# A four-branch expert layer on eight cores: four hidden chunks of the first shared expert as plain float32 products instead of two

## The chip, the cores and the metric

The kernel runs on all 8 cores of one Trainium2 chip, one program per core, each on its own eighth of the batch, with no exchange between the cores. The metric is the device time in microseconds of the slowest core. Three executions of the kernel before took 91.65, 91.67 and 102.19 us; their median is 91.67 us.

## What is computed

Each of 64 sequences (64 tokens of 256 numbers) goes through two shared experts and one expert of five that its label picks; all three are two-layer networks with a ReLU. A gate made from the first tokens weighs the three results, and the input is added.

```python
def _dense(x, wi_, wo_):
    return jax.nn.relu(x @ wi_) @ wo_
s0 = _dense(x, swi[0], swo[0])        # first shared expert: 256 -> 1024 -> 256
s1 = _dense(x, swi[1], swo[1])        # second shared expert
h = jax.nn.relu(jnp.einsum('bsd,bdf->bsf', x, wi[type_label]))
eo = jnp.einsum('bsf,bfd->bsd', h, wo[type_label])
gate_in = jnp.concatenate([eo[:, 0], s0[:, 0], s1[:, 0]], axis=-1)
w = jax.nn.softmax(jax.nn.relu(gate_in @ g1) @ g2, axis=-1)
return eo * w[:, 0] + s0 * w[:, 1] + s1 * w[:, 2]     # x is added to it
```

All of it is in float32. A core has 8 sequences, that is 512 tokens.

## The kernel before

**Two ways to a float32 product.** A *plain* product gives TensorE the float32 operands as they are (L449); the trace shows each such matmul as two records. A *split* product cuts each operand into an upper part (a copy to the type fp32r, made by ScalarE: `upper`, L574, for weights, L599 for x, `relu_A` through L544 for the hidden values) and the rest (a subtraction on VectorE: `lower`, L683, for weights, L775 for x, `low_A` through L666 for the hidden values), and adds three fp32r matmuls: upper by upper, upper by lower, lower by upper (L314). Each of these is one record.

**The first expert (A).** Its 1024 hidden features are 8 chunks of 128; the contraction over 256 inputs is two halves c=0 and c=1 (`DC` = 2). Chunk f is computed in PSUM bank `hid[f % 4]`, 128 features by 512 tokens. The first `PLAIN` = 2 chunks are plain, with the half c outermost (L443 to L451): both chunks for c=0, then both for c=1. The other 6 are split (`hidden_A`), six matmuls each. Each chunk is then taken by `relu_A` and `low_A`, and its bank is free for chunk f+4 (`hid_free`). Behind the eight chunks, TensorE runs the second layer (`project_A`, L333 and L335), then the label's experts ("twins" with 64 tokens and "duos" with 128) and the second expert (B), in one written order. All engines run orders written out by hand; semaphores join them.

**Loads.** SyncE's queue issues x and the weights. The first weights come in pieces bounded by `WIA_ENDS`: half 0 of the plain chunks, half 1 of the plain chunks, and three pieces of 512 columns for the split ones, each with its own semaphore. `PIECES` lists what is split, and `w_lo_done` counts the pieces finished. The label's experts are fetched by indirect DMAs from GpSimd (`gather`), once VectorE has worked out the rows (`row_of`, L734). A warm-up matmul on ones (L442) stands at the head of TensorE's order.

Of the kernel before, what the change touches and what calls it, by code (L numbers as in the profile page):

```python
# [14 lines left out]
P = 128  # L15
# [5 lines left out]
DC, FC = D // P, F // P  # L21
WCOL = DC * F
K3 = 1 + NSH
H = WCOL // 2
Q = H // 2
# [8 lines left out]
UNIT_PLACE = (4, 0, 2, 6)  # L34
PT = 2 * S

PLAIN = 2
LAG = 4
BLOCKS = TOK // P
GROUP = 32  # L40
# [44 lines left out]

WIA_ENDS = (0, PLAIN * P, 2 * PLAIN * P, H, H + Q, WCOL)


def wiA_col(f, c):

    return (c * PLAIN + f) * P if f < PLAIN else (f * DC + c) * P


def build(nc):
# [14 lines left out]
    with ctx:  # L111
# [6 lines left out]
        def sem(name):  # L118
            return ctx.enter_context(nc.semaphore(name))
# [3 lines left out]
        raw_A, raw_B = (raw[0], raw[1]), (raw[3], raw[7])  # L123
# [4 lines left out]
        home = [(w[:, 0, :], w[:, 1, :]) for w in both]  # L128
# [36 lines left out]
        job_bank = [bank(f"job_bank{i}") for i in range(2)]  # L165

        x_loaded = [sem(f"x_loaded{c}") for c in range(DC)]
        wiA_loaded, woA_loaded = [sem(f"wiA_loaded{i}") for i in range(5)], [sem(f"woA_loaded{i}") for i in range(2)]
        wB_loaded = [sem("wiB_loaded"), sem("woB_loaded")]
        gathered = [[sem(f"wi{j}_gathered"), sem(f"wo{j}_gathered")] for j in range(JOBS)]  # L170
        meta_loaded, g_loaded, eye_loaded = sem("meta_loaded"), sem("g_loaded"), sem("eye_loaded")
# [3 lines left out]
        w_hi_done, w_lo_done = sem("w_hi_done"), sem("w_lo_done")  # L175
# [13 lines left out]
        block = ctx.enter_context(nc.Block())  # L189


        PIECES = [(raw_A[0], *home[0], a, b) for a, b in zip(WIA_ENDS[2:-1], WIA_ENDS[3:])]
        for src, to in ((raw_A[1], home[1]), (raw_job[0][1], home[0]), (raw_job[1][1], home[1]), (raw_B[0], home[2]), (raw_B[1], home[0])):
            PIECES += [(src, *to, 0, H), (src, *to, H, WCOL)]
        A_WI, (A_WO, DUO1_WO, DUO2_WO, B_WI, B_WO) = 0, range(3, len(PIECES), 2)

        def block_of(w, a, b):

            return w[P * a:P * b].rearrange("(p n) -> p n", p=P)
# [10 lines left out]
        def batch_at(eng, place):  # L210

            return eng.value_load(batch_of[0:1, place:place + 1], min_val=0, max_val=B - 1)

        def by_batch(a, b):
            return a[:, :, :].rearrange("p c (t b) -> p c t b", b=B)[:, :, :, bass.ds(b, 1)].rearrange("p c t o -> p c (t o)")

        @block.sync
        def _(sp):
            def load_wiA(i):
                a, b = WIA_ENDS[i:i + 2]  # L220
                sp.dma_start(raw_A[0][:, a:b], block_of(swi_in[0], a, b)).then_inc(wiA_loaded[i], 16)

            for c in range(DC):
                sp.dma_start(x_raw[:, c, :], x_in[c]).then_inc(x_loaded[c], 16)
                load_wiA(c)
            load_wiA(2)
            load_wiA(3)
            load_wiA(4)
            for i in range(2):
                sp.dma_start(raw_A[1][:, i * H:(i + 1) * H], block_of(swo_in[0], i * H, (i + 1) * H)).then_inc(woA_loaded[i], 16)  # L230
            sp.dma_start(eye[:, :], eye_in).then_inc(eye_loaded, 16)
            sp.dma_start(fold[:, :], fold_in).then_inc(g_loaded, 16)


            sp.wait_ge(gathered[1][1], 16)
            sp.wait_ge(hid_full, T1_KEEP + 2)
            sp.dma_start(raw_B[0][:, :], block_of(swi_in[1], 0, WCOL)).then_inc(wB_loaded[0], 16)

            sp.wait_ge(gathered[4][1], 16)
            sp.wait_ge(w_lo_done, DUO1_WO + 2)  # L240
            sp.dma_start(raw_B[1][:, :], block_of(swo_in[1], 0, WCOL)).then_inc(wB_loaded[1], 16)
            sp.dma_start(g1_sb[:, :, :], g1_in.rearrange("p (j n) -> p j n", n=D)).then_inc(g_loaded, 16)
            sp.dma_start(g2_sb[:, :, :], g2_in.rearrange("p (m k) -> p m k", k=K3)).then_inc(g_loaded, 16)

            sp.wait_ge(hid_full, T2_KEEP + 2)
            sp.dma_start(x_tok, xt_in).then_inc(xt_loaded, 16)
            for u in range(4):
                sp.wait_ge(e_written[u], 16)
            sp.dma_start(e_out[:, :, :], e_rows.rearrange("(k p) d -> p k d", p=P)).then_inc(e_loaded, 16)
            for k in (2, 3):  # L250
                sp.wait_ge(out_done, 1 + k)
                sp.dma_start(out[k], acc[:, k, :]).then_inc(stored, 16)
            sp.wait_ge(stored, 16 * 3)

        @block.gpsimd
        def _(pool):
            pool.memset(ones[:, :], 1.0).then_inc(ones_done, 1)

            def gather(j, i):
                w = (wi_in, wo_in)[i]  # L260
                pool.indirect_dma_start(raw_job[j][i][:, :], None, w, bass.IndirectOffsetOnAxis(row_of[:, j:j + 1], 0)  # L261
                                        ).then_inc(gathered[j][i], 16)

            pool.wait_ge(rows_named, 1)
            for i in range(2):
                for j in UNIT_JOBS[TWINS1]:
                    gather(j, i)
            gather(0, 0)
            gather(0, 1)
            gather(1, 0)  # L270


            pool.wait_ge(x_loaded[0], 16)
            pool.wait_ge(x_loaded[1], 16)
            pool.wait_ge(placed, 1)
            for place in (0, 1, 2, 3, 6, 7):
                pool.tensor_copy(xs_raw[:, :, place * S:(place + 1) * S], by_batch(x_raw, batch_at(pool, place))).then_inc(xs_rest_done, 1)


            pool.wait_ge(hid_full, PLAIN)  # L280
            pool.wait_ge(w_lo_done, A_WI + 3)
            gather(1, 1)

            pool.wait_ge(w_lo_done, A_WO + 2)
            gather(4, 0)

            pool.wait_ge(hid_full, T1_KEEP + 2)
            gather(5, 0)

            pool.wait_ge(unit_done, TWINS1 + 1)  # L290
            gather(4, 1)
            gather(5, 1)


            pool.wait_ge(e_rows_named, 1)
            for u in range(4):
                pool.wait_ge(unit_copied, u + 1)
                to = bass.IndirectOffsetOnAxis(row_to[:, UNIT_PLACE[u] // 2:UNIT_PLACE[u] // 2 + 1], 0)
                pool.indirect_dma_start(e_rows, to, unit_out[u % 2][:, :], None).then_inc(e_written[u], 16)  # L299

        @block.tensor
        def _(pe):
# [14 lines left out]

            def hidden_A(f):
                pe.wait_ge(x_lo_done, DC)
                pe.wait_ge(w_lo_done, A_WI + f // 2)  # L320
                hidden_split(f, f * DC * P, *home[0], 0, TOK)

            def hidden_B(f):
# [119 lines left out]

            for c in range(DC):
                pe.wait_ge(x_loaded[c], 16)
                pe.wait_ge(wiA_loaded[c], 16)
                for f in range(PLAIN):
                    o = wiA_col(f, c)
                    mm = pe.matmul(hid[f][:, :], raw_A[0][:, o:o + P], x_raw[:, c, :], start=(c == 0), stop=(c == DC - 1),  # L449
                                   skip_group_check=True)  # L450
                    if c == DC - 1:  # L451
                        mm.then_inc(hid_full, 1)
            for f in range(PLAIN, FC):
                hidden_A(f)
# [85 lines left out]
        def _(act):  # L540
            def take(q, to, frm, how=ACT.Relu):

                act.wait_ge(hid_full, q + 1)
                act.activation(to, frm, how).then_inc(hid_taken, 1)  # L544

            def relu_A(f):
                take(f, h_hi[:, f, :], hid[f % HIDS][:, :])
# [24 lines left out]
            def upper(k):  # L572
                src, hi, _, a, b = PIECES[k]
                act.activation(hi[:, a:b], src[:, a:b], ACT.Copy).then_inc(w_hi_done, 1)  # L574
# [22 lines left out]
            for c in range(DC):  # L597
                act.wait_ge(x_loaded[c], 16)
                act.activation(x_hi[:, c], x_raw[:, c], ACT.Copy).then_inc(x_hi_done, 1)  # L599
            for i in range(3):  # L600
                act.wait_ge(wiA_loaded[2 + i], 16)
                upper(A_WI + i)
            for f in range(4):
                relu_A(f)
            act.wait_ge(woA_loaded[0], 16)
            upper(A_WO)
            relu_A(4)
# [55 lines left out]
        def _(dve):  # L663
# [5 lines left out]
            def low_A(f):  # L669
                low(f, h_lo[:, f, :], h_hi[:, f, :], hid[f % HIDS][:, :])  # L670
# [9 lines left out]
            def lower(k):  # L680
                src, hi, lo, a, b = PIECES[k]
                dve.wait_ge(w_hi_done, k + 1)
                dve.tensor_tensor(lo[:, a:b], src[:, a:b], hi[:, a:b].bitcast(F32), ALU.subtract).then_inc(w_lo_done, 1)  # L683
# [89 lines left out]
            for c in range(DC):  # L773
                dve.wait_ge(x_hi_done, c + 1)
                dve.tensor_tensor(x_lo[:, c], x_raw[:, c], x_hi[:, c].bitcast(F32), ALU.subtract).then_inc(x_lo_done, 1)  # L775
            for i in range(3):
                lower(A_WI + i)
            for f in range(4):
                low_A(f)
            lower(A_WO)  # L780
            low_A(4)
            rank_batches()
# [110 lines left out]
```

## Time and profile before

| | us |
|---|---|
| median of three runs | 91.67 |
| the profiled execution's own time | 91.2 |
| its span on the slowest core (core 7) | 89.3 |
| spans of the eight cores | 87.5 to 89.3 |
| TensorE busy on core 7 | 83.0 (93% of the span) |
| VectorE, ScalarE, GpSimd busy | 42.4, 34.8, 20.8 |
| first plain matmul to the end of the plain stage | 4.49 to 10.79 |

A row of a timeline gives the start in us from the span's first instruction, the duration in us (of all that are merged in it, with xN), the engine, the line of the kernel, the operation, output<-inputs and shapes. PE is TensorE's matmuls, PEld its weight loads, which run ahead of the matmul they belong to. Matmul records overlap by the pipeline's depth, so the price of one in a stream is the distance between starts, not the duration of the record. The chain of waits tells the same time without overlap.

### The profile page before, as it was taken

How to read it: one execution, taken by the hardware profiler on the slowest of the kernel's cores; microseconds unless marked ns; L12 is line 12 of the kernel's file. 1: busy time of each engine (PE TensorE's matmuls, PEld its weight loads, DVE VectorE, ACT ScalarE, POOL GpSimd, SP SyncE). 2: the span in 40 equal slices, each digit the busy share in tenths (PEclk: the TensorE clock that was granted, in tenths of full speed). 3: DMA queues.
4: the chain of work that ended last, by engine and by line, in shares of the span. 5: the costliest groups of instructions: out<-in, count | busy, mean ns of one | idle time of the engine just before them, and what ended most of it. 6: DMA issues, size and time to landing. Idle time of an engine off the chain costs nothing.

```text
span 89.3 us, 1289 instructions; the slowest of 8 cores (87.5 to 89.3 us)
## 1 busy us (share of the span) xinstructions
PE 83.0 (93%) x488; PEld 62.2 (70%) x488; DVE 42.4 (47%) x83; ACT 34.8 (39%) x59; POOL 20.8 (23%) x27
## 2 busy tenths in 40 slices
PE   5399999999999999999999999999999999999930
PEld 2052588888734989759988358865888899689920
DVE  0188696999300001781387306758163541109930
ACT  4404769563014403752393353965434221030000
POOL 1005777708682100007505200400400000000000
PEclk9999999999999999999999999999999999999997
DMA  2969999999999999999999999981027000000052
GB/s 17 267 175 315 324 316 366 345 316 341 319 352 338 334 338 352 349 367 327 338 345 327 367 367 380 282 301 40 4 59 231 0 0 0 0 0 7 0 187 48
DMA packets 5462, 20.40 MB, mean 229 GB/s; under 512 B 976, under 2 KB 2384, under 8 KB 3664
## 3 DMA queue, kind: packets, MB, share of 16 engines
q0 software_dynamic: 1920, 13.11, 42.4%
q1 hardware_dynamic: 3120, 6.89, 25.0%
q10 hardware_dynamic: 416, 0.32, 1.2%
q8 instruction: 4, 0.07, 0.3%
q14 instruction: 2, 0.02, 0.0%
HBM read 19.27 MB, written 1.05 MB: 228 GB/s over the span
## 4 chain that ended last, share of the span: by engine, by line
PE 91%; DMA 4%; DVE 1%; issue 0%; SPq 0%
PE hid L314 22%; PE hid L370 8%; PE job_bank L435 8%; PE hid L408 8%; PE hid L449 7%; PE out_bank L354 7%; PE job_bank L354 7%; PE job_bank L386 4%; PE out_bank L333 4%; PE job_bank L333 4%; DMA raw<-swi_in 4%; PE job_bank L388 2%; PE job_bank L335 2%; PE out_bank L335 2%; PE hid L420 2%; PE job_bank L500 1%
## 5 line engine op out<-in xcount | busy, mean ns | idle before, releaser
L314 PE MATMUL hid<-x_hi,home 128*128 128x512 f32 x56 | 19.2, 404 | 0.0
L683 DVE TENSOR_TENSOR home<-raw,home 128x1024 fp32r<-128x1024 f32 (+1 forms) x13 | 14.2, 1101 | 6.5 <-ACT home L574 6.4
L666 DVE SCALAR_TENSOR_TENSOR h_lo<-hid,h_hi 128x512 fp32r<-128x512 f32 x18 | 12.1, 688 | 9.7 <-ACT h_hi L544 7.9
L544 ACT ACTIVATE h_hi<-hid 128x512 fp32r<-128x512 f32 x18 | 10.6, 596 | 11.8 <-PE hid L314 8.9
L574 ACT ACTIVATE home<-raw 128x1024 fp32r<-128x1024 f32 (+1 forms) x13 | 12.1, 954 | 1.7 <-DMA raw<-swi_in 1.7
L314 PEld LDWEIGHTS hid<-x_hi,home 128*128 128x128 f32 x56 | 10.5, 188 | 2.7 <-issue 0.6
L314 PE MATMUL hid<-x_lo,home 128*128 128x512 f32 x28 | 11.0, 392 | 0.0
L261 POOL DMA_INDIRECT raw<-wi_in,row_of x6 | 6.7, 1120 | 9.6 <-DVE row_of L734 6.7
L261 POOL DMA_INDIRECT raw<-wo_in,row_of x6 | 5.8, 974 | 12.5 <-PE job_bank L435 11.1
L299 POOL DMA_INDIRECT e_rows<-unit_out,row_to x4 | 4.7, 1162 | 16.8 <-DVE unit_out L767 10.7
L370 PE MATMUL hid<-xs_raw,raw 128*128 128x128 f32 x64 | 7.7, 276 | 0.0
L370 PEld LDWEIGHTS hid<-xs_raw,raw 128*128 128x128 f32 x64 | 7.4, 192 | 0.5 <-issue 0.4
L449 PE MATMUL hid<-x_raw,raw 128*128 128x512 f32 x8 | 6.3, 957 | 1.4 <-DMA raw<-swi_in 1.4
L435 PE MATMUL job_bank<-raw,h_plain 128*64 128x256 f32 x64 | 7.3, 382 | 0.0
L408 PE MATMUL hid<-raw,xs_raw 128*64 128x512 f32 x32 | 7.3, 598 | 0.0
L354 PE MATMUL out_bank<-home,h_hi 128*128 128x256 f32 x32 | 7.1, 291 | 0.0
L449 PEld LDWEIGHTS hid<-x_raw,raw 128*128 128x128 f32 x8 | 2.3, 307 | 6.1 <-DMA x_raw<-x_in 3.7
L791 DVE TENSOR_TENSOR s_out<-job_bank,s_out 128x256 f32<-128x256 f32 x2 | 0.8, 420 | 12.1 <-ACT s_out L623 12.1
L435 PEld LDWEIGHTS job_bank<-raw,h_plain 128*64 128x64 f32 x64 | 4.4, 137 | 2.5 <-issue 0.4
L333 PE MATMUL out_bank<-home,h_hi 128*128 128x512 f32 x16 | 6.1, 407 | 0.0
L314 PEld LDWEIGHTS hid<-x_lo,home 128*128 128x128 f32 x28 | 5.3, 189 | 1.1 <-issue 0.2
L333 PE MATMUL job_bank<-home,h_hi 128*128 128x512 f32 x16 | 6.0, 397 | 0.0
(100 smaller groups left out, 116.5 us busy)
## 6 DMA issues: line engine op xcount, KB each, us to landing
raw<-swo_in SPq DMA_DIRECT2D x2, 512.0 KB
raw<-swi_in SPq DMA_DIRECT2D x1, 1024.0 KB, 10.8
raw<-swo_in SPq DMA_DIRECT2D x1, 1024.0 KB, 6.9
raw<-swi_in SPq DMA_DIRECT2D x3, 256.0 KB, 6.2
g_sb<-g_in SPq DMA_DIRECT2D x1, 768.0 KB
x_raw<-x_in SPq DMA_DIRECT2D x2, 256.0 KB, 4.2
xs_raw<-xt_in SPq DMA_DIRECT2D x1, 512.0 KB, 9.0
e_out<-e_rows SPq DMA_DIRECT2D x1, 512.0 KB, 3.7
```

The source lines that it names most:

```text
L261: pool.indirect_dma_start(raw_job[j][i][:, :], None, w, bass.IndirectOffsetOnAxis(row_of[:, j:j + 1], 0)).then_inc(gathered[j][i], 16)
L314: mm = pe.matmul(hid[q % HIDS][:, 0:n], w[:, o:o + P], x[:, c, x0:x0 + n], start=(c == 0 and i == 0), stop=(c == DC - 1 and i == 2))
L333: pe.matmul(A_to[k][:, :].rearrange("p (i d) -> p i d", d=D), h_hi[:, f, t], both[1][:, :, f * D:(f + 1) * D], start=(f == 0), stop=False, ...
L354: mm = pe.matmul(B_to[k], h[:, f, k * P:(k + 1) * P], w[:, f * D:(f + 1) * D], start=(f == 0 and i == 0), stop=(f == FC - 1 and i == 2))
L370: mm = pe.matmul(hid[q % HIDS][:, g * PT:(g + 1) * PT], raw_job[j][0][:, o:o + P], xs_raw[:, c, x0:x0 + PT], start=(g == 0 and c == 0), st ...
L408: mm = pe.matmul(to[i * S:(i + 1) * S], xs_raw[:, c, x0:x0 + S], w[:, half, c], start=(c == 0), stop=(c == DC - 1), skip_group_check=True)
L435: mm = pe.matmul(unit_bank(u)[i * S:(i + 1) * S, 0:D], h_plain[:, f, i * S:(i + 1) * S], raw_job[j][1][:, f * D:(f + 1) * D], start=(f == ...
L449: mm = pe.matmul(hid[f][:, :], raw_A[0][:, o:o + P], x_raw[:, c, :], start=(c == 0), stop=(c == DC - 1), skip_group_check=True)
L544: act.activation(to, frm, how).then_inc(hid_taken, 1)
L574: act.activation(hi[:, a:b], src[:, a:b], ACT.Copy).then_inc(w_hi_done, 1)
L666: dve.scalar_tensor_tensor(out=to, in0=frm, scalar=0.0, in1=upper_part.bitcast(F32), op0=ALU.max, op1=ALU.subtract).then_inc(h_lo_done, 1)
L683: dve.tensor_tensor(lo[:, a:b], src[:, a:b], hi[:, a:b].bitcast(F32), ALU.subtract).then_inc(w_lo_done, 1)
```

## The change

`PLAIN` goes from 2 to 4: chunks 0 to 3 of the first expert are plain, chunks 4 to 7 split. The plain stage is still half by half: four chunks for c=0, four for c=1. The weights of these four come in four pieces of 256 columns, each with two chunks of one half, and TensorE waits for a piece every second chunk. Of the split weights two pieces of 512 columns remain. ScalarE and VectorE make the upper and lower part of two pieces instead of three, and turn to the first hidden chunk between the two. Nothing behind the first expert's hidden chunks is changed.

```diff
-PLAIN = 2
+PLAIN = 4
...
-WIA_ENDS = (0, PLAIN * P, 2 * PLAIN * P, H, H + Q, WCOL)
+EARLY = 2 * DC
+WIA_ENDS = (*range(0, H, H // EARLY), H, H + Q, WCOL)
...
             for c in range(DC):
                 sp.dma_start(x_raw[:, c, :], x_in[c]).then_inc(x_loaded[c], 16)
-                load_wiA(c)
-            load_wiA(2)
-            load_wiA(3)
-            load_wiA(4)
+                load_wiA(2 * c)
+                load_wiA(2 * c + 1)
+            load_wiA(EARLY)
+            load_wiA(EARLY + 1)
...
             pool.wait_ge(hid_full, PLAIN)
-            pool.wait_ge(w_lo_done, A_WI + 3)
+            pool.wait_ge(w_lo_done, A_WI + 2)
             gather(1, 1)
...
             def hidden_A(f):
                 pe.wait_ge(x_lo_done, DC)
-                pe.wait_ge(w_lo_done, A_WI + f // 2)
+                pe.wait_ge(w_lo_done, A_WI + 1 + (f - PLAIN) // 2)
...
             for c in range(DC):
                 pe.wait_ge(x_loaded[c], 16)
-                pe.wait_ge(wiA_loaded[c], 16)
                 for f in range(PLAIN):
+                    if f % 2 == 0:
+                        pe.wait_ge(wiA_loaded[2 * c + f // 2], 16)
...
-            for i in range(3):
-                act.wait_ge(wiA_loaded[2 + i], 16)
-                upper(A_WI + i)
-            for f in range(4):
-                relu_A(f)
+            act.wait_ge(wiA_loaded[EARLY], 16)
+            upper(A_WI)
+            relu_A(0)
+            act.wait_ge(wiA_loaded[EARLY + 1], 16)
+            upper(A_WI + 1)
+            relu_A(1)
+            relu_A(2)
+            relu_A(3)
...
-            for i in range(3):
-                lower(A_WI + i)
-            for f in range(4):
-                low_A(f)
+            lower(A_WI)
+            low_A(0)
+            lower(A_WI + 1)
+            low_A(1)
+            low_A(2)
+            low_A(3)
```

How it moves TensorE's order: the head of the program, before. L449 are the plain products, L314 the split ones; hid0 to hid3 are the banks of the chunks.

```order
L442 MATMUL hid3<-ones 128x512 [waits ones_done]
L449 MATMUL hid0<-x_raw,raw0 128x512 [waits wiA_loaded0,x_loaded0]
L449 MATMUL hid1<-x_raw,raw0 128x512
L449 MATMUL hid0<-x_raw,raw0 128x512 [waits wiA_loaded1,x_loaded1]
L449 MATMUL hid1<-x_raw,raw0 128x512
L314 MATMUL hid2<-x_hi,home0 128x512 [waits w_lo_done,x_lo_done]
L314 MATMUL hid2<-x_lo,home0 128x512
L314 MATMUL hid2<-x_hi,home0 128x512 x2
L314 MATMUL hid2<-x_lo,home0 128x512
L314 MATMUL hid2<-x_hi,home0 128x512
```

And the same place now (L451 are the plain products, L315 the split ones).

```order
L451 MATMUL hid0<-x_raw,raw0 128x512 [waits wiA_loaded0,x_loaded0]
L451 MATMUL hid1<-x_raw,raw0 128x512
L451 MATMUL hid2<-x_raw,raw0 128x512 [waits wiA_loaded1]
L451 MATMUL hid3<-x_raw,raw0 128x512
L451 MATMUL hid0<-x_raw,raw0 128x512 [waits wiA_loaded2,x_loaded1]
L451 MATMUL hid1<-x_raw,raw0 128x512
L451 MATMUL hid2<-x_raw,raw0 128x512 [waits wiA_loaded3]
L451 MATMUL hid3<-x_raw,raw0 128x512
L315 MATMUL hid0<-x_hi,home0 128x512 [waits hid_taken,h_lo_done,w_lo_done,x_lo_done]
L315 MATMUL hid0<-x_lo,home0 128x512
```

Four plain matmuls (two chunks by two halves) have come in ahead of the half c=1 and behind it, and the twelve split ones of hid2 and hid3 are gone; the first split chunk is now one that waits for its bank.

ScalarE's order from the second half of x to the eighth chunk, before (L574 is `upper`, L544 `relu_A`):

```order
L599 ACTIVATE x_hi<-x_raw 128x512 [waits x_loaded1]
L574 ACTIVATE home0<-raw0 128x512 [waits wiA_loaded2]
L574 ACTIVATE home0<-raw0 128x512 [waits wiA_loaded3]
L574 ACTIVATE home0<-raw0 128x512 [waits wiA_loaded4]
L544 ACTIVATE h_hi<-hid0 128x512 [waits hid_full]
L544 ACTIVATE h_hi<-hid1 128x512 [waits hid_full]
L544 ACTIVATE h_hi<-hid2 128x512 [waits hid_full]
L544 ACTIVATE h_hi<-hid3 128x512 [waits hid_full]
L574 ACTIVATE home1<-raw1 128x1024 [waits woA_loaded0]
```

And now:

```order
L601 ACTIVATE x_hi<-x_raw 128x512 [waits x_loaded1]
L576 ACTIVATE home0<-raw0 128x512 [waits wiA_loaded4]
L546 ACTIVATE h_hi<-hid0 128x512 [waits hid_full]
L576 ACTIVATE home0<-raw0 128x512 [waits wiA_loaded5]
L546 ACTIVATE h_hi<-hid1 128x512 [waits hid_full]
L546 ACTIVATE h_hi<-hid2 128x512 [waits hid_full]
L546 ACTIVATE h_hi<-hid3 128x512 [waits hid_full]
L576 ACTIVATE home1<-raw1 128x1024 [waits woA_loaded0]
```

One weight piece is gone, and the second of the two that are left stands behind the first hidden chunk; VectorE's order has moved in the same way.

## Rows read from the trace of the kernel before

**Rows 1.** Spans and mean granted TensorE clock: the earliest-starting core and the slowest

```profile
core 4: 87.7 us, clock 0.994
...
core 7: 89.3 us, clock 0.995
```

**Rows 2.** The page: TensorE's busy time, and the engines' shares of the chain

```profile
PE 83.0 (93%) x488; PEld 62.2 (70%) x488; DVE 42.4 (47%) x83; ACT 34.8 (39%) x59; POOL 20.8 (23%) x27
...
PE 91%; DMA 4%; DVE 1%; issue 0%; SPq 0%
```

**Rows 3.** The chain of waits on core 7: start, us, what

```profile
1.18 3.18 DMA raw<-swi_in
...
4.49 6.29 PE hid L449 x8
10.79 8.19 PE hid L314 x36
18.97 0.23 PE out_bank L333
...
24.61 3.58 PE hid L408 x16
...
79.68 5.86 PE job_bank L354 x48
```

**Rows 4.** Timeline of the weight loads on core 7, plain stage and first split chunk

```profile
6.33 0.33 PEld L449 LDWEIGHTS hid<-x_raw,raw 128*128 128x128 f32 x1 [0.52 <-issue]
...
8.89 0.33 PEld L449 LDWEIGHTS hid<-x_raw,raw 128*128 128x128 f32 x1 [0.52 <-issue]
9.75 0.21 PEld L449 LDWEIGHTS hid<-x_raw,raw 128*128 128x128 f32 x1 [0.52 <-issue]
10.20 0.19 PEld L314 LDWEIGHTS hid<-x_hi,home 128*128 128x128 f32 x1 [0.24 <-issue]
```

**Rows 5.** Windows, core 7: stretch, busy (count) by engine, granted clock, DMA

```profile
4.40:7.90 3.50, 3.41 (x4) 1.46 (x5) 3.05 (x15) 0.83 (x2) 0.21 (x1) 1.00 0.82 218
```

**Rows 6.** Timeline of the weight loads on core 5

```profile
9.65 0.19 PEld L449 LDWEIGHTS hid<-x_raw,raw 128*128 128x128 f32 x1 [0.49 <-issue]
10.08 0.19 PEld L449 LDWEIGHTS hid<-x_raw,raw 128*128 128x128 f32 x1 [0.24 <-issue]
10.51 0.19 PEld L314 LDWEIGHTS hid<-x_hi,home 128*128 128x128 f32 x1 [0.24 <-issue]
```

**Rows 7.** Timeline of the weight loads on core 4

```profile
4.01 0.50 PEld L449 LDWEIGHTS hid<-x_raw,raw 128*128 128x128 f32 x2 [2.51 <-DMA x_raw<-x_in]
...
7.77 0.47 PEld L449 LDWEIGHTS hid<-x_raw,raw 128*128 128x128 f32 x2 [1.54 <-DMA x_raw<-x_in]
8.47 0.19 PEld L449 LDWEIGHTS hid<-x_raw,raw 128*128 128x128 f32 x1 [0.24 <-issue]
```

**Rows 8.** Timeline of the weight loads on core 1

```profile
5.01 0.50 PEld L449 LDWEIGHTS hid<-x_raw,raw 128*128 128x128 f32 x2 [3.50 <-DMA x_raw<-x_in]
...
10.29 0.34 PEld L449 LDWEIGHTS hid<-x_raw,raw 128*128 128x128 f32 x1 [0.52 <-issue]
```

**Rows 9.** Timeline of ScalarE on core 7: weight parts, first hidden chunks, gathered x

```profile
10.48 0.63 ACT L574 ACTIVATE home<-raw 128x512 fp32r<-128x512 f32 x1 [0.39 <-DMA raw<-swi_in]
11.02 1.79 ACT L544 ACTIVATE h_hi<-hid 128x512 fp32r<-128x512 f32 x3
...
14.06 1.05 ACT L574 ACTIVATE home<-raw 128x1024 fp32r<-128x1024 f32 x1
...
20.84 0.82 ACT L616 ACTIVATE xs_raw<-x_raw 128x128 f32 x2 [1.23 <-issue]
```

**Rows 10.** Timeline of VectorE on core 7: lower parts of weights and of a chunk

```profile
11.14 0.69 DVE L683 TENSOR_TENSOR home<-raw,home 128x512 fp32r<-128x512 f32 x1 [0.33 <-ACT home L574]
...
15.15 1.23 DVE L683 TENSOR_TENSOR home<-raw,home 128x1024 fp32r<-128x1024 f32 x1 [0.26 <-ACT home L574]
16.29 0.68 DVE L666 SCALAR_TENSOR_TENSOR h_lo<-hid,h_hi 128x512 fp32r<-128x512 f32 x1
```

More of the change, by code:

```diff
@@ L167, in build @@
         x_loaded = [sem(f"x_loaded{c}") for c in range(DC)]
-        wiA_loaded, woA_loaded = [sem(f"wiA_loaded{i}") for i in range(5)], [sem(f"woA_loaded{i}") for i in range(2)]
+        wiA_loaded, woA_loaded = [sem(f"wiA_loaded{i}") for i in range(EARLY + 2)], [sem(f"woA_loaded{i}") for i in range(2)]
         wB_loaded = [sem("wiB_loaded"), sem("woB_loaded")]
@@ L189, in build @@
         block = ctx.enter_context(nc.Block())
-        PIECES = [(raw_A[0], *home[0], a, b) for a, b in zip(WIA_ENDS[2:-1], WIA_ENDS[3:])]
+        PIECES = [(raw_A[0], *home[0], a, b) for a, b in zip(WIA_ENDS[EARLY:-1], WIA_ENDS[EARLY + 1:])]
         for src, to in ((raw_A[1], home[1]), (raw_job[0][1], home[0]), (raw_job[1][1], home[1]), (raw_B[0], home[2]), (raw_B[1], home[0])):
             PIECES += [(src, *to, 0, H), (src, *to, H, WCOL)]
-        A_WI, (A_WO, DUO1_WO, DUO2_WO, B_WI, B_WO) = 0, range(3, len(PIECES), 2)
+        A_WI, (A_WO, DUO1_WO, DUO2_WO, B_WI, B_WO) = 0, range(2, len(PIECES), 2)
         def block_of(w, a, b):
@@ L866 @@
     swi = laid_in(L0_cond_swi)
-    n = WIA_ENDS[2]
+    n = PLAIN * DC * P
     early = swi[0, :, 0:n].reshape(P, PLAIN, DC, P).transpose(0, 2, 1, 3).reshape(P, n)
```

## The prediction, made before the changed kernel was run

> **What bounds the kernel now.** I read the spans of the cores first: they lie close together and the granted clock is near full on each [rows 1], so the program is judged on one core, 7. The page then says that TensorE is busy for 93% of the span and carries 91% of the chain that ended last [rows 2]. That share is an average, so I followed the chain in order of time [rows 3]. It starts with a transfer: TensorE sits until the first weight piece has landed, issued at 1.18 us, and starts the plain products at 4.49 us. From there the chain is one TensorE group after the other down to the last projection at 79.68 us, with no wait worth a tenth of a microsecond. Whatever adds TensorE time behind 4.49 us is paid in full, whatever removes it is gained in full, and work taken from ScalarE, VectorE or a queue is worth nothing as such.
>
> The chain also prices the two stages that the change trades. The plain stage is 8 records in 6.29 us, the split stage 36 records in 8.19 us, that is 0.2275 us each [rows 3]. The plain records hide two prices. On core 7 the weight loads of the plain stage take 0.33 us while TensorE is slow and 0.19 to 0.21 us from 9.75 us on; the distance between two starts is 0.86 us in the first part (8.89 to 9.75) [rows 4]. Core 5 shows the fast price: starts at 9.65, 10.08 and 10.51 us, 0.43 us apart, with loads of 0.19 us [rows 6]. So a plain record costs 0.86 us while the array runs at its lower level (1.2 GHz) and 0.43 us at the upper (2.4 GHz). The granted clock reads 1.00 in both [rows 5]; the loads' durations tell the level, that column does not. The first fast load comes 5.3 us after the first plain matmul on core 7, about 4.4 us on cores 4 and 5 (4.01 to 8.47 on core 4 [rows 7]), and core 1 is still slow 5.3 us after its start (5.01 to 10.29) [rows 8].
>
> **The change, part by part.** *Plain products added.* Two chunks by two halves are 4 matmuls, 8 records. Which price do they pay? They start at the same moment as before, since the two transfers that the first one waits for keep their place at the head of SyncE's queue, and TensorE is kept busy from then on in both kernels. Let the clock rise at the same moment. Then as much work is done before the rise as before, and every added record pushes work that runs behind the rise: the price is the fast one, 8 x 0.43 = 3.44 us. If the rise comes 5.3 us after the start, 6 records are slow and 10 fast, and the plain stage ends at about 14.1 us.
>
> *Split products removed.* Two chunks by six matmuls, 12 x 0.2275 = 2.73 us, all on the chain [rows 3]. The price is again the fast one.
>
> The sum on TensorE is 3.44 - 2.73 = **+0.71 us**. At the same level a plain matmul is 0.86 us and the three split ones that stand for it 0.68 us; the change buys the slower kind four times.
>
> A row of the Trainium skill gives another ratio. Its page "FP8 and Floating Point Precision", section "TensorE Precision Notes", says that true float32 takes four passes through the array. With a pass priced as one of the split records, the ratio would be four to three: 16 passes added, 12 removed, an estimate of 4 x 0.2275 = +0.91 us. The starts of core 5 make two passes 0.43 us and not 0.455, so I keep 0.71.
>
> *The wait for the second half of x.* On core 4 the fifth plain record's load is at 7.77 us; four slow records from 4.01 us end at 4.01 + 4 x 0.86 = 7.45 us, so about 0.3 us goes to that wait [rows 7]. With eight records in the half c=0 it is hidden: the half lasts over 5 us. The added piece ahead of x's second half is half as long as it, so it can't delay it by as much. But core 4 is 1.6 us shorter than core 7 [rows 1]; on core 7 four slow records reach from 4.49 to 7.9 us without a gap (3.41 busy of the 3.41 us that are left of that window) [rows 5]. Credit on the slowest core: 0, with 0.3 us as its upper bound.
>
> *The second weight piece, new wait.* TensorE needs it after four records, at 7.9 us. It has the place in the queue that x's second half had, is half as long, and x's second half was there at 7.77 us at the latest. Cost 0; upper bound 0.3 us (core 4's wait), on an early core.
>
> *Banks.* The first split chunk (f=4) now goes into hid0. Its last plain record ends 6 fast records before the stage's end: 14.1 - 2.6 = 11.5 us. ScalarE takes 0.60 (three in 1.79) [rows 9] and VectorE 0.68 [rows 10], so the bank is free at about 12.8 us, 1.3 us before it is wanted. Chunk 5 wants hid1 at 15.4 us; it is full at 12.4 and free by 13.8. Both hide; if that cover went, each 0.1 us of lateness would be paid once.
>
> *Weight parts.* The first split piece is not in doubt (the last of the three was taken at 10.48 us before [rows 9], and the first is wanted at 14.1 now). The second is now behind `relu_A(0)`: ScalarE 12.1 to 12.7, VectorE (0.69) to about 13.5 us, wanted by chunk 6 at 14.1 + 2.73 = 16.8 us. The first half of the output weights is behind `relu_A(3)`: 14.1 + 0.6 + 1.05 + 1.23 = 17.0 us, wanted at 18.97 + 0.71 = 19.7 us [rows 3, 9, 10]. All hidden, by 2.7 us or more. The piece taken off ScalarE (0.63) and VectorE (0.69) is worth 0, neither is waited for.
>
> *The rest of VectorE's order.* `low_A(4)` ends about 0.8 us later, so the places are named and x is gathered 0.8 us later; ScalarE's gathered part ends at 21.66 + 0.8 = 22.5 us, and TensorE wants it at 24.61 + 0.71 = 25.3 us [rows 3, 9]. GpSimd's later gather moves with it, behind transfers that are already queued. Cost 0.
>
> The rest of the program is the same and shifts by the same 0.71 us. Against the profiled execution this is 91.2 + 0.71 = 91.9 us; the median of the runs shown is 0.47 us above that execution, so I put it on the median: 91.67 + 0.71 = **92.4 us**.
>
> **Rivals.** *(a) No difference, 91.7 us.* The rise of the clock comes earlier and gives the 0.71 us back. Each microsecond that the rise moves is worth half a microsecond, since a record is 0.86 on one side and 0.43 on the other: it would have to come 1.4 us earlier on the slowest core, at 3.9 us after the start. For it: the lags of cores 4 and 5 (4.4) are nearly that, the slowest core's 5.3 is at the long end, and the change removes the gap on early cores. Against it: the change fills no gap on core 7, so nothing makes its lag shorter but chance. To pass 2% on the fast side the rise would have to come 5.1 us earlier, before 4.49 us + 0.2: all but excluded. The Trainium skill ("TensorE: Matmul & The Clock Gate", section "Part 1: The HAM clock gate") has the slow level as the default that activity releases; by that rule a denser start could only help, and it speaks for (a) and not for (c).
>
> *(b) Equal passes, 92.6 us.* The plain record behind the rise costs 0.455 instead of 0.43 us: 91.67 + 0.91. Against it are two distances of core 5 to the hundredth; for it only that these are two.
>
> *(c) Slower by over 2%, 93.5 us and more.* The rise comes later. It needs 1.83 us in all, 1.12 beyond my sum, so 2.2 us of delay: a lag of 7.5 us on the slowest core, against 5.3 there and 5.3 or more on core 1. The place would be the half c=0, if TensorE stood still at 7.9 us for the second weight piece or at the turn to c=1. From that point the slow level would go on through the second half, and some eight records would cost 0.86. The small packets of these pieces speak for it; that nothing was late by more than 0.3 us on any core that I read speaks against.
>
> *(d)* The change does what its text says: TensorE's order shows eight plain matmuls and four split chunks. I see no way for it not to.
>
> **How the numbers follow.** The forecast has 0.72, with its own range 92.0 to 92.9: the 0.3 us of x's wait below, (b) and executions' scatter (0.3%, 0.28 us) above. (a), between 91.4 and 92.0, has 0.16; (b) 0.06, inside the range; (c) 0.04; faster by over 2% (below 89.8) 0.02, with nothing in the trace for it. 2% is about what a measurement of this kernel tells from no change. That gives 0.02 faster, 0.94 the same, 0.04 slower. The range for 8 in 10 takes the forecast, (b) and half of (a), and room above for a rise up to 1.5 us late: 91.6 to 93.2 us.
>
> **What would show it.** Chain of waits: a plain group of 16 records in 9.4 to 10.2 us, a split group of 24 in 5.46 us, and from the first projection to the end the same 66.6 us as before. Weight loads: 5 to 7 slow distances of 0.86 us, the rest 0.43. No wait of TensorE between the plain and the split group. It would be wrong if plain distances behind the rise were not 0.43, if the first projection did not start at 19.7 us on a core that started at 4.5 us with a lag of 5.3, or if a bank, a weight part or a label's transfer stood in the chain.

## The result, and the profile after

| | kernel before | changed kernel |
|---|---|---|
| median of 22 executions each, us | 91.5 | 92.3 |
| ratio of the undisturbed executions, 95% interval | 1 | 1.0057 (1.0036 to 1.0078) |
| profiled execution, its span (slowest core), us | 91.2, 89.3 | 91.7, 89.6 |

The change costs 0.57%, 0.52 us (0.33 to 0.71) of 91.5 us, clear of noise and far inside 2%. The forecast was 92.4 us, +0.71. One of the 22 executions before and nine of the changed kernel took over 101 us, with cores at a granted clock of 0.84; the ratio leaves them out (the medians without them are 91.5 and 92.0 us), and cores are called undisturbed below when their granted clock is over 0.985.

The page of the changed kernel: TensorE's busy time and the chain's shares, to be set beside [rows 2].

```profile
PE 83.6 (93%) x484; PEld 61.6 (69%) x484; DVE 41.7 (47%) x82; ACT 34.1 (38%) x58; POOL 19.8 (22%) x27
...
PE 91%; DMA 4%; DVE 1%; issue 0%; SPq 0%
```

TensorE has 4 records fewer (8 plain in, 12 split out) and is busy 0.6 us longer; ScalarE and VectorE have each lost 0.7 us, and that bought nothing. The bound is the same.

The chain of waits on the changed kernel's core 7 (start, us, what), which starts about as early as core 7 before [rows 3]:

```profile
4.20 9.27 PE hid L451 x16
13.46 5.45 PE hid L315 x24
...
79.62 5.86 PE job_bank L355 x48
```

The plain group has 16 records in 9.27 us, the split group 24 in 5.45, and the first projection starts at 18.91 us. From there to the last record it is 85.48 - 18.91 = 66.57 us; before it was 85.54 - 18.97 = 66.57 us [rows 3]. So what the change does to TensorE lies in the first 19 us. From the first plain matmul to the first projection core 7 takes 14.48 us before and 14.71 us now, only 0.23 us more, because its clock rises sooner this time: 4.4 us after the first plain matmul instead of 5.3. One core is a poor measure, then; the eight together are counted further down.

The spans hold one thing more, which the prediction did not look at: the *tail*, from the last TensorE record to the end of the span, in which the output is stored. On core 7 it is 3.8 us before and 2.7 us now (spans of 89.3 and 88.2 us), and this tail, not TensorE, made core 7 the slowest core before: on core 1 TensorE ended 0.9 us later (86.43 against 85.54 us), with a tail of 2.7 us. Its span and the last TensorE group of its chain, kernel before:

```profile
core 1: 89.1 us, clock 1.000
...
80.57 5.86 PE job_bank L354 x48
```

Over the eight cores the tail is 3.1 us before and 2.7 us now.

Core 3, one of the two longest, has nearly the lag of core 7 before:

```profile
5.16 9.67 PE hid L451 x16
14.83 5.46 PE hid L315 x24
20.29 0.23 PE out_bank L334
```

Its first projection starts 15.13 us behind its first plain matmul. The prediction had named 19.7 - 4.49 = 15.2 us for such a core. Its weight loads:

```profile
8.70 0.34 PEld L451 LDWEIGHTS hid<-x_raw,raw 128*128 128x128 f32 x1 [0.52 <-issue]
9.56 0.34 PEld L451 LDWEIGHTS hid<-x_raw,raw 128*128 128x128 f32 x1 [0.52 <-issue]
10.37 0.19 PEld L451 LDWEIGHTS hid<-x_raw,raw 128*128 128x128 f32 x1 [0.48 <-issue]
10.80 0.19 PEld L451 LDWEIGHTS hid<-x_raw,raw 128*128 128x128 f32 x1 [0.24 <-issue]
11.23 0.19 PEld L451 LDWEIGHTS hid<-x_raw,raw 128*128 128x128 f32 x1 [0.24 <-issue]
...
14.24 0.19 PEld L315 LDWEIGHTS hid<-x_hi,home 128*128 128x128 f32 x1 [0.24 <-issue]
14.67 0.19 PEld L315 LDWEIGHTS hid<-x_lo,home 128*128 128x128 f32 x1 [0.24 <-issue]
```

Distances of 0.86 us at the lower level, of 0.43 us behind the rise, nine of them in a row from 10.37 to 14.24 us (3.87 / 9 = 0.43). That settles the price that had rested on two distances [rows 6]: nine records at the 0.455 us of rival (b) would take 4.10 us. There is no gap at the turn to the split products. The rise comes 5.2 us after this core's first plain matmul at 5.16 us. On six of the other cores the lag is 4.2 to 5.8 us, and on core 0 it is 3.2 (4.42 to 7.60), which is also the shortest core, 87.8 us.

### The profile page after: what moved, and what is told of

It is laid out like the page before. It is cut to its first block, busy times and chain, and to the rows that moved or that the text cites. A ratio compares the mean times of both kernels' runs of the same rounds, so it can differ in the third digit from the quotient of the medians.

```text
span 89.6 us, 1278 instructions; the slowest of 8 cores (87.8 to 89.6 us)
## 1 busy us (share of the span) xinstructions
PE 83.6 (93%) x484; PEld 61.6 (69%) x484; DVE 41.7 (47%) x82; ACT 34.1 (38%) x58; POOL 19.8 (22%) x27
## 4 chain that ended last, share of the span: by engine, by line
PE 91%; DMA 4%; DVE 1%; issue 0%; SPq 0%
PE hid L315 19%; PE hid L451 11%; PE hid L371 8%; PE job_bank L436 8%; PE hid L409 8%; PE out_bank L355 7%; PE job_bank L355 7%; PE job_bank L387 4%; PE out_bank L334 4%; DMA raw<-swi_in 4%; PE job_bank L334 4%; PE job_bank L389 2%; PE job_bank L336 2%; PE out_bank L336 2%; PE hid L421 2%; PE job_bank L502 1%
## 5 line engine op out<-in xcount | busy, mean ns | idle before, releaser
L315 PE MATMUL hid<-x_hi,home 128*128 128x512 f32 x48 | 16.7, 406 | 0.0
L688 DVE TENSOR_TENSOR home<-raw,home 128x1024 fp32r<-128x1024 f32 (+1 forms) x12 | 13.5, 1137 | 6.6 <-ACT home L576 6.6
L576 ACT ACTIVATE home<-raw 128x1024 fp32r<-128x1024 f32 (+1 forms) x12 | 11.5, 982 | 2.1 <-DMA raw<-swi_in 2.1
L451 PE MATMUL hid<-x_raw,raw 128*128 128x512 f32 x16 | 9.7, 771 | 2.1 <-DMA raw<-swi_in 2.1
L315 PEld LDWEIGHTS hid<-x_hi,home 128*128 128x128 f32 x48 | 9.0, 188 | 2.4 <-issue 0.6
L451 PEld LDWEIGHTS hid<-x_raw,raw 128*128 128x128 f32 x16 | 3.9, 251 | 8.6 <-issue 5.0
L315 PE MATMUL hid<-x_lo,home 128*128 128x512 f32 x24 | 9.4, 393 | 0.0
L262 POOL DMA_INDIRECT raw<-wo_in,row_of x6 | 5.6, 941 | 12.5 <-PE job_bank L436 11.1
L262 POOL DMA_INDIRECT raw<-wi_in,row_of x6 | 6.0, 999 | 10.3 <-DVE row_of L739 7.4
L355 PE MATMUL job_bank<-home,h_hi 128*128 128x256 f32 x32 | 6.0, 285 | 0.0
```

Source lines behind the costliest of these rows:

```text
L315: mm = pe.matmul(hid[q % HIDS][:, 0:n], w[:, o:o + P], x[:, c, x0:x0 + n], start=(c == 0 and i == 0), stop=(c == DC - 1 and i == 2))
L355: mm = pe.matmul(B_to[k], h[:, f, k * P:(k + 1) * P], w[:, f * D:(f + 1) * D], start=(f == 0 and i == 0), stop=(f == FC - 1 and i == 2))
```

## The experiments

My theory: the change is an exchange of TensorE time at the upper level, 8 records of 0.43 us against 12 of 0.2275, and nothing else of it is on the chain. The rivals are: the added records pay the lower level's price; the passes are equal (0.455 us a record); or the gain hidden in waits (x's second half, split weights) is larger than I read. A mean of spans over 40 and more undisturbed cores has a standard error of about 0.1 us.

### The two terms, each by itself

The plain products of the half c=0 made three times over in the kernel before (8 records more, same output):

```diff
-                for f in range(PLAIN):
+                for f in (*range(PLAIN), *range(PLAIN), *range(PLAIN)) if c == 0 else range(PLAIN):
```

> The kernel before, with the two plain products of the half c=0 made three times over (4 matmuls, 8 records more, the last one counts, the output is the same). Theory of the prediction: whatever is added ahead of the clock's rise pushes work behind it, so 8 x 0.43 = +3.44 us on the chain, less at most 0.3 us on a core that used to wait for x's second half: +3.1 to +3.4 us against the kernel before. Rival: the slow price is paid for part of it, +5 us or more.

The first time most cores were at a granted clock of 0.84, those of the kernel before too (105.63 us against 101.64), so the price can't be read from it. On another chip:

> The kernel before with the two plain products of the half c=0 made three times over, a second time, beside the split products made again. Theory: +3.1 to +3.4 us against the kernel before, 0.4 to 0.7 us above the kernel with 12 split matmuls more. Rival: slow price for part of the records, +5 us or more.

The split products of c=0 made three times over in chunks 2 and 3 (12 records more):

```diff
-                for c in range(DC):
+                halves = (0, 0, 0, 1) if q in (2, 3) else (0, 1)
+                for k, c in enumerate(halves):
...
-                                       start=(c == 0 and i == 0), stop=(c == DC - 1 and i == 2))
+                                       start=(c == 0 and i == 0), stop=(i == 2 and (*halves, 0)[k + 1] == 0))
```

> The kernel before, with the three split matmuls of the half c=0 made three times over in chunks 2 and 3 (12 matmuls more, the output is the same). Theory: 12 x 0.2275 = +2.73 us; the difference to the kernel with the plain products repeated is the change's own price, 0.71 us by the sum, 0.4 to 0.7 with the wait for x's second half taken off. Rival (equal passes, 0.455 us per plain record): difference 0.91 us.

Measured: plain, ratio 1.0376 (1.0338 to 1.0414), +3.44 us of 91.46. Split, 1.0307 (1.0256 to 1.0358), +2.80 us. The terms of the sum were 3.44 and 2.73. By the means of the spans (92.07 and 91.62 us, 40 cores each, against 88.90) they are 3.17 and 2.72 us, so that the first ratio meets 3.44 to the hundredth is in part luck: its interval is 0.35 us wide to each side. The difference of the two is 0.63 us by the ratios and 0.45 us by the means. The chain with the plain products repeated, core 5:

```profile
4.98 10.07 PE hid L449 x16
15.06 8.21 PE hid L314 x36
```

And with the split ones repeated, core 6:

```profile
4.44 6.04 PE hid L450 x8
...
10.51 11.16 PE hid L315 x48
```

The second group is 48 records; 48 x 0.2275 = 10.92 us, so 0.24 us of it is probably a wait. On this core the plain stage was over at 10.48 us. Five of the eight cores show 10.91 to 11.00 us. On core 7 the plain stage was over at 10.28 us, and its chain leads through the first split weights, which came later than that. Both terms hold within their intervals. The price of the lower level (+5 us) is out. The difference of 0.91 us that equal passes would give lies above both measures, though inside what the ratios allow; the nine distances above are the stronger evidence against it.

### Does the warm-up in front of the gap matter?

```diff
-WARMUP = 1
+WARMUP = 0
```

> The kernel before without its warm-up matmul. In the kernel before the warm-up ends at 3.08 us and TensorE then stands still for 1.4 us. Theory (the lag of the rise counts from the start of the unbroken stretch, which is the plain stage's first matmul): the same time, within 0.3 us. Rival (the warm-up in front of the gap already shortens the lag): 0.5 to 1.7 us slower.

Ratio 1.0018 (0.9972 to 1.0065), and the means of the spans are 88.90 us (86 cores) and 88.89 us (136 cores). The warm-up matmul of the kernel before does nothing measurable, which is what a lag that starts with the plain stage would give. But one core of this trace shows what I had not expected, weight loads of core 5:

```profile
7.94 0.19 PEld L449 LDWEIGHTS hid<-x_raw,raw 128*128 128x128 f32 x1 [0.21 <-issue]
8.37 0.19 PEld L449 LDWEIGHTS hid<-x_raw,raw 128*128 128x128 f32 x1 [0.24 <-issue]
8.80 0.19 PEld L449 LDWEIGHTS hid<-x_raw,raw 128*128 128x128 f32 x1 [0.24 <-issue]
10.59 0.19 PEld L314 LDWEIGHTS hid<-x_hi,home 128*128 128x128 f32 x1 [1.60 <-issue]
```

And its chain:

```profile
2.59 6.50 DMA raw<-swi_in
9.12 0.64 ACT home L574
9.78 0.70 DVE home L683
10.62 8.42 PE hid L314 x36
```

The rise came early (by 7.94 us), the plain stage ran out, and TensorE stood still until the first split weights were there: landed at 9.09 us, upper part, lower part, 10.6 us. Of the early rise 0.8 us (9.81 to 10.62) was lost on this core; core 6, with its first fast load at 8.43 us, waited 0.1 us. There is a *floor* of about 10 us under the first split product (9.7 to 10.6 us over the cores of these traces that met it), and the first 0.8 us of two more plain chunks would have been free on core 5. So the change's price depends on the rise after all, on its early side.

### An early rise on purpose

A warm-up that reaches to the plain stage, on the kernel before and on the changed one:

```diff
-WARMUP = 1
+WARMUP = 2
```

> The kernel before, with two warm-up matmuls on ones instead of one. TensorE is then busy from 1.0 to about 4.6 us and on, without the gap of 1.4 us ahead of the plain stage. Theory: the lag of the clock's rise (4.1 to 6.0 us before) counts from 1.0 instead of 4.5 us, the rise comes about 3 us earlier, each microsecond is worth half: -1.2 to -1.7 us, with cores that could start before 4.6 us up to 0.6 us later. Rival: the lag does not hang on the gap, and the time is the same or up to 0.5 us longer.

> The changed kernel, with two warm-up matmuls instead of one. Theory: the change's price is at the fast level wherever the rise is, so the difference to the kernel before with two warm-up matmuls is again +0.5 to +0.7 us. Rival: the change's price hangs on where the rise falls, and the difference is 0 or over 1.2 us.

On that first chip the one undisturbed execution of the kernel before with this warm-up took 91.14 us against 91.90, and the changed kernel had none in six, all of its cores being at 0.83 to 0.84. The trace led to a new theory, tested on the second chip:

> The kernel before with two warm-up matmuls, a second time. The first one's trace shows the half c=0 run out before x's second half has landed at 7.55 us (core 2). Theory now: the rise comes 3 us earlier, but only part of its worth is kept, since TensorE then stands at x's second half; mean of the spans 0.2 to 0.6 us below the kernel before, and a narrower spread. Rival: all of it is kept, -1.2 us or more.

> The changed kernel with two warm-up matmuls, a second time, beside the kernel before with two. Revised theory: with the early rise TensorE has to wait for x's second half in the kernel before, and the four added plain products fill that wait, so the change costs 0.0 to 0.4 us here instead of 0.5 to 0.7, or even gains. Rival (the prediction's sum holds at any place of the rise): +0.7 us.

Kernel before with two warm-ups: ratio 0.9963 (0.9939 to 0.9987) to the kernel before, mean span 88.73 us (86 cores). Changed kernel with two: 0.9926 (0.9874 to 0.9978), mean span 88.17 us (50 cores). The kernel before with one: 88.90 us (128 cores). The early rise was made for 1.2 to 1.7 us. The kernel before keeps 0.34 us of them by the ratio and 0.17 us by the means; the changed kernel keeps 0.68 us by the ratio, and 1.1 us against its own mean span of 89.27 us (152 cores, other chips). Side by side the change now *gains* 0.56 us of mean span. That it gains time is not shown: the two ratios differ by 0.3 us, their intervals overlap, and the second rests on three executions. A fourth took 91.94 us with every core at full clock, and with it the mean time is 91.12 us for both kernels.

The loads on core 5 of the kernel before with two warm-ups show where most of its gain went:

```profile
6.28 0.22 PEld L449 LDWEIGHTS hid<-x_raw,raw 128*128 128x128 f32 x1 [0.52 <-issue]
8.44 0.30 PEld L449 LDWEIGHTS hid<-x_raw,raw 128*128 128x128 f32 x2 [1.93 <-DMA x_raw<-x_in]
...
9.40 0.19 PEld L449 LDWEIGHTS hid<-x_raw,raw 128*128 128x128 f32 x1 [0.24 <-issue]
10.46 0.19 PEld L314 LDWEIGHTS hid<-x_hi,home 128*128 128x128 f32 x1 [0.87 <-issue]
```

It waits for x's second half, and then for the split weights; the first split product starts at 10.49 us, near the 10.62 us above. The tail takes a share too: it is 3.5 us in the mean of this trace's cores, against 3.1 us in the kernel before. The chain of the changed kernel with two warm-ups, core 3:

```profile
4.96 7.11 PE hid L451 x16
12.06 5.46 PE hid L315 x24
```

Sixteen plain records at 0.43 us back to back, about 0.2 us of wait at the turn to the split products (7.11 us for 16 x 0.43 = 6.88), and the first projection at 17.5 us, 1.4 us ahead of the kernel before [rows 3]. The changed kernel has a floor of its own, as core 2 of this execution shows:

```profile
3.54 6.79 DMA raw<-swi_in
10.36 0.64 ACT home L576
11.02 0.69 DVE home L688
11.72 0.61 DVE h_lo L671
12.46 5.70 PE hid L315 x24
```

The first split weights are issued at 3.54 us here, behind more pieces than before, and with the parts of the first hidden chunk the first split product comes 0.5 us after the plain stage is over. But core 5 of the same execution started at 5.42 us, after the warm-up had run out at 4.78 us without a rise, and its lag started anew: still slow at 9.81 us, a plain group of 9.63 us, a span of 89.8 us and with it the time, 91.94 us. I tried to close that hole with a third warm-up matmul of 256 columns on both kernels:

```diff
-WARMUP = 1
+WARMUP = 2
...
                 pe.matmul(hid[HIDS - 1][:, :], ones[:, :], ones[:, 0:1].to_broadcast([P, 512]), start=True, stop=True)
+            pe.matmul(hid[HIDS - 1][:, 0:256], ones[:, :], ones[:, 0:1].to_broadcast([P, 256]), start=True, stop=True)
```

> The changed kernel with two warm-up matmuls and a third of 256 columns, so that TensorE has no gap before the plain stage on the late cores either (with two, a core that started at 5.4 us had its rise only at 10.6 us). Theory: no core keeps a late rise, spans of the cores within 0.5 us of each other, slowest core about 88.6 us, time 0.7 to 1.1 us below the kernel before, which beats both kernels. Rival: the longer warm-up delays every core by 0.4 to 0.8 us and gives nothing.

> The kernel before with two warm-up matmuls and a third of 256 columns. Theory: as with two, TensorE has an early rise but stands at x's second half and at the first split weights, so the first split matmul starts no earlier than about 10 us; 0.2 to 0.5 us below the kernel before, and 0.2 to 0.6 us above the changed kernel with the same warm-up. Rival (the change always costs 0.7 us): 0.7 us below the changed kernel with the same warm-up.

The changed kernel with it took 101.57 us (101.34 to 101.88, six executions), the kernel before 101.87 us (101.45 to 101.99, eight). Spans and granted clocks of the changed kernel's profiled execution (two of the eight rows):

```profile
core 0: 98.6 us, clock 0.831
...
core 7: 99.2 us, clock 0.832
```

All its cores were at 0.83 to 0.84 in all six executions, on a chip on which none of 17 executions of the kernel before, taken beside them, had such a core (of the kernel without a warm-up, four of 12 had). Neither time says anything on the theory; on this chip the longer warm-up can't be had. Why it is so, no run here separates. The start itself did what was meant: that core 0 has its plain group in 7.54 us. On the kernel before, two cores stayed at full clock (88.7 and 88.6 us), and their first split products start at 10.00 and 9.88 us: the floor again.

### A floor raised

Last, the first weight piece was taken off SyncE's queue and issued by ScalarE ahead of the labels' table, to start TensorE earlier (in the changed kernel in the same way):

```diff
-                load_wiA(c)
+                if c > 0:
+                    load_wiA(c)
...
+            act.dma_start(raw_A[0][:, 0:WIA_ENDS[1]], block_of(swi_in[0], 0, WIA_ENDS[1])).then_inc(wiA_loaded[0], 16)
             act.dma_start(meta[:, :], meta_in).then_inc(meta_loaded, 16)
```

> The kernel before with the first weight piece (the one whose landing ends TensorE's first wait, 4.36 us on core 7) issued from ScalarE's queue ahead of the labels' table, beside x's first half instead of behind it. Theory: it lands up to 0.4 us earlier, the plain stage starts that much earlier and the rise with it: 0.2 to 0.4 us below the kernel before. Rival: x's first half lands no earlier, so the start does not move, and the table and the experts' transfers come 0.4 us later: 0 to 0.4 us slower.

> The changed kernel with its first weight piece issued in the same way. Theory: the change's price does not hang on the start, so it lies 0.5 to 0.7 us above the kernel before with the same issue. Rival (the early start lets the kernel before run into its first split weights, which are ready at about 10 us whatever TensorE does): 0.0 to 0.4 us above it.

Kernel before: ratio 1.0150 (1.0090 to 1.0209), slower by 1.4 us: the theory had the sign wrong, and the rival the size. TensorE did start earlier, at 4.35 us in the mean of the profiled cores against 4.63, but it did not help. Changed kernel: 1.0029 (0.9986 to 1.0071), which leaves out four of its 13 executions at 93.8 to 95.8 us; with all of them its median is 92.74 us against 93.70. The mean spans, over all executions, are 90.38 us (45 cores) and 89.49 us (101), against 89.37 us of the kernel before. The chain of the kernel before with this issue, core 6:

```profile
1.21 6.20 DMA meta<-meta_in
...
10.44 0.23 DVE row_of L736
10.67 1.20 DVE x_lo L777 x2
11.86 0.61 DVE home L685
12.61 8.45 PE hid L315 x36
```

The labels' table now lands at 7.41 us instead of 4.17 (the start of the first operation that reads it before), with 128 KB ahead of it on its queue. VectorE names the rows *before* it makes x's lower part, so the whole row moves: the first split product waits until 12.6 us. The floor is raised by 2 us. The changed kernel with this issue, core 0:

```profile
4.58 8.49 PE hid L452 x16
13.08 5.47 PE hid L316 x24
```

Its plain stage ends at 13.08 us and covers all of it. Here the change saves 0.9 us of mean span, and the two ratios lie 1.2% apart in the same direction. In the kernel as it was it cost about 0.4 us of mean span (89.27 against 88.9 us, on different chips) and 0.5 us of time. Neither the theory (+0.5 to +0.7) nor the rival (0.0 to +0.4) had a gain. The gain would probably be larger without a new wait: on cores 0 to 3 of this execution TensorE is held up near 50 us by a transfer of an expert's weights (landed at 50.37 us on core 0), and core 1 takes 93.6 us. The late table is its likely cause, which was not tested; the kernel before with the same issue has this wait on one core of eight.

## Why the prediction held, and where a step of it did not

- *The bound.* TensorE is 91% of the chain in both, and the last 66.57 us are the same to the hundredth on core 7. What ScalarE and VectorE were spared is worth nothing.
- *Plain and split terms.* Predicted +3.44 and -2.73 us; alone on the chip they are +3.44 and 2.80 us by the ratios, 3.17 and 2.72 us by the mean spans. The 0.43 us per record is confirmed by nine distances in a row. My estimate of +0.91 us took the four passes of the Trainium skill's page "FP8 and Floating Point Precision" (section "TensorE Precision Notes") and priced each as a split record. It is the pricing that the trace contradicts: a quarter of a plain matmul is 0.86 / 4 = 0.215 us, a split record 0.2275 us. Whether a matmul is four passes, its two records don't show.
- *The sum.* +0.71 us against +0.52 (0.33 to 0.71): at the edge of the interval. On TensorE it holds better than that. From the first plain matmul to the first projection the eight cores take 14.27 us in the mean before and 14.85 us now, +0.58 us, with mean lags of 4.98 and 4.81 us; 0.17 us of lag is worth 0.08, so at equal lags it is +0.66 us.
- *What the sum left out.* Two things are candidates for the missing 0.19 us, and neither was measured as such. One is the step on waits: I gave x's second half no credit on the slowest core and found no floor at the split weights. The runs with no warm-up and with two, and the kernel with its split products repeated, show these waits on cores with an early rise, where added chunks cost less. The other is the tail. TensorE ended 0.71 us later in the mean of the changed kernel's cores (86.18 against 85.47 us), and the spans grew by 0.33 us only (88.58 to 88.90). To judge the program on core 7 was a misreading: half of the 1.6 us between cores 4 and 7 [rows 1] is tail.
- *The price at the upper level wherever the rise falls.* This step missed. It holds as long as TensorE is never idle before the first split product. Cores that started at 4.3 to 4.6 us and rose at 7.9, 8.4 and 8.8 us were idle there, for 0.8, 0.1 and 0.2 us, so the bound is a rise at about 9 us. With the early rise the sign turned in the mean spans (88.17 against 88.73 us), with the late table too (89.49 against 90.38).
- *The lag.* Predicted 5 to 7 slow distances; lags of 3.2 to 5.8 us are 3.7 to 6.8 of them. Rival (a), no difference through an earlier rise, did not come: the lags are spread much as before (4.4 to 6.0 us). Closing the gap in front moved the first fast load from 8.5 to 11.1 us down to 4.2 to 7.2 us on the cores without one, and a core that kept a gap kept its late rise (10.6 us). That agrees with the Trainium skill ("TensorE: Matmul & The Clock Gate", "Part 1: The HAM clock gate"), by which the slow level is the default and activity releases it.
- *Banks, weight pieces, VectorE's order.* No such wait is in the chain on any core of the changed kernel. The profiled execution took 91.7 us, 0.2 us less than the forecast for it (91.9). That the median of 22 was 92.3 us for 92.4 is luck: it holds the nine executions over 101 us, and without them it is 92.0 us.
- *Rival (c)* did not happen; the second weight piece was waited for only with the early rise (0.5 us on core 2 of the changed kernel with two warm-ups).

## What to carry to other kernels

Price an exchange on the bounding engine from the distance between starts at the clock level at which the work runs, and then ask from when on that engine would have had to wait anyway: work put in front of such a floor is free, behind it it is paid in full. The same edit is a loss of 0.5 us of time on a full TensorE and a gain of 0.6 to 0.9 us of mean span where the first transfers are the bound. Read this on the cores that started early as well as on the slowest one, since a program's eight traces are eight samples of where its clock rises. And ask what made the slowest core the slowest: here it was the storing of the output, which the change does not touch. And a small table that starts a long chain belongs ahead of bulk on its queue: 128 KB in front of it cost 1.4 us.

## What was not expected of the hardware

- A warm-up matmul with a gap of 1.4 us behind it does nothing that was measured (88.90 and 88.89 us mean span without and with it).
- A longer warm-up, with 256 columns more than two full ones, went with a granted clock of 0.83 to 0.84 on all eight cores in six of six executions and a time of 101.6 us, where the kernel before had no such core in 17. With two full ones, on another chip, three of seven executions of the changed kernel had such cores, one of 11 of the kernel before with two, and none of 16 with one.
- Two DMAs of 128 and 60 KB on one queue can land far apart: on core 6 of the kernel before the first had landed by 4.4 us, the second, issued 0.4 us after it, at 7.4 us. Where the second was the first of its queue it was there at 3.7 to 5.0 us (eight cores); behind the 128 KB at 6.5 to 7.4 us in the kernel before and at 4.9 to 6.5 us in the changed one.
- The tail goes with how far apart two neighbours end (cores 0 and 1, 2 and 3, 4 and 5, 6 and 7). In all traces here, of cores at full clock, it is 3.2 to 3.8 us on both cores of the 15 pairs whose last TensorE records end within 0.5 us of each other, and 2.6 to 3.0 us in the 10 pairs that end over 1 us apart. A change that makes neighbours end together can so lose part of its gain there. Why, no run separates.
